# Two narrow attentions put into one block each: what is cleared on which engine, in which order projections and values are made, and where the output projection stands

## The edit

Each call now has two blocks, `normalise` and one for all the rest. `normalise` takes a function for GpSimd, which clears `queries_in` and makes and spreads the constant rows of `keys_in`; before, GpSimd cleared `queries_in` and VectorE did the rest in the attention's block. The memsets of `strip_hi` and `strip_lo` go from VectorE to GpSimd, to the start of the second block. The first projections are issued ahead of the values, with values of 2, 2 and 4 tiles behind the first, second and third. In the loop the reciprocals, sums and products of a finished half come later: 9 steps behind `READ` in place of 4 in D, 7 in place of 4 in B. The output projection of the first sequence stands behind the loop, ahead of the reciprocals of the last half, and only the second sequence's stands behind them; the last product on GpSimd is done in two parts. `yt_hi` and `yt_lo` lie in the space of `keys_in` and `queries_in`.

```diff
-def normalise(core, src, norm, eps, rms_eps=None, weight_dram=None, ahead=None, keep=None):
...
+
+        @block.gpsimd
+        def _(pool):
+            if beside is not None:
+                beside(pool, made)
...
-    AHEAD, PLACED, SPLIT, GAP = (26, 10, 20, 2) if shape.keys_each else (12, 6, 10, 1)
+    AHEAD, PLACED, SPLIT = (26, 10, 20) if shape.keys_each else (12, 6, 10)
+    INVERT, GAP = (9, 2) if shape.keys_each else (7, 1)
...
+            def prepare(pool, made):
+
+                G = nc.gpsimd
+                G.iota(row[:, :], pattern=[[0, 1]], base=0, channel_multiplier=1).then_inc(made, 1)
+                G.memset(queries_in[:, :, :, :, :].bitcast(F32), 0.0)
+                pool.wait_ge(made, 1)
+                G.tensor_copy(second[:, :], row[:, :]).then_inc(made, 1)
+                pool.wait_ge(made, 2)
+                for a in range(2):
+                    G.tensor_scalar(ones[:, a:a + 1], second[:, :], 6.0 * W + 1.0 + a, None, ALU.subtract).then_inc(made, 1)
+                pool.wait_ge(made, 4)
+                G.tensor_scalar(second[:, :], second[:, :], 4.0 * W - 0.5, None, ALU.subtract).then_inc(made, 1)
+                G.tensor_tensor(ones[:, :], ones[:, :], ones[:, :], ALU.mult).then_inc(made, 1)
+                pool.wait_ge(made, 6)
+                G.tensor_tensor(second[:, :], second[:, :], second[:, :], ALU.mult).then_inc(made, 1)
+                G.tensor_scalar(ones[:, :], ones[:, :], 1.0, None, ALU.is_equal).then_inc(made, 1)
+                pool.wait_ge(made, 8)
+                G.tensor_scalar(second[:, :], second[:, :], 4.0 * W * W, -1.0, ALU.is_gt, ALU.mult)
+                for s in range(SLOTS):
+                    G.tensor_copy(keys_in[:, s, :], ones[:, s % 2:s % 2 + 1].to_broadcast([P, TOK]))
+
+            normalise(core, x, "ln", 1e-5, ahead=load, beside=prepare)
...
-            STEPS = ALL_TILES + LEAD + PV + READ + 6 * GAP + 4
+            STEPS = ALL_TILES + LEAD + PV + 2
+            EARLY = PRE + STAGED
+            LAM_BANKS = (SB, SB + 1, OB, OB + 1)
+            OUT_BANKS = (SB, SB + 1, PB, TB + 2, TB, TB + 1, OB, OB + 1)
+            PIECE = TOK // 4
+            yt_hi = place_in(keys_in[:, :, :], ROWS, 0, OT, TOK)
+            yt_lo = place_in(queries_in[:, :, :, :, :].rearrange("p s u r n -> p (s u r) n"), ROWS, 0, OT, TOK)
...
+            def early(step, value):
+
+                for n in range(EARLY):
+                    step(n)
+                    for t in v_tiles(n):
+                        value(t)
...
@@ -1948,12 +1953,11 @@
...
+                take_outputs(HALVES - 1)
...
-                G.iota(row[:, :], pattern=[[0, 1]], base=0, channel_multiplier=1).then_inc(made, 1)
-                G.memset(queries_in[:, :, :, :, :].bitcast(F32), 0.0).then_inc(padded, 1)
...
+                for strip in (strip_hi, strip_lo):
+                    G.memset(strip[:, :].bitcast(F32), 0.0).then_inc(cleared, 1)
+                pool.wait_ge(cleared, 4)
+                for strip in (strip_hi, strip_lo):
+                    G.memset(strip[:, ZEROS:].rearrange("p (n d) -> p n d", d=STRIP)[:, :, 2 * W:2 * W + 1].bitcast(F32),
+                             1.0).then_inc(strips_clear, 1)
+
...
-                def multiply(u):
-
+                def multiply(u, k=0, parts=1):
+
+                    cols = slice(k * SEQ // parts, (k + 1) * SEQ // parts)
                     pool.wait_ge(added, u + 1)
-                    pool.wait_ge(inverted, 4 * (u + 1))
-                    G.tensor_tensor(whole(u), whole(u), sums[:, :], ALU.mult).then_inc(combined, 1)
+                    pool.wait_ge(inverted, 4 * u + 4 * (k + 1) // parts)
+                    G.tensor_tensor(whole(u)[:, cols], whole(u)[:, cols], sums[:, cols], ALU.mult).then_inc(combined, 1)
...
-                        if s == finished(u) + READ + 4:
+                        if s == finished(u) + READ + INVERT:
                             add(u)
-                        if s == finished(u) + READ + 5 + 4 * GAP:
+                        if s == finished(u) + READ + INVERT + 1 + 4 * GAP:
                             multiply(u)
+                add(HALVES - 1)
+                for k in range(2):
+                    multiply(HALVES - 1, k, 2)
...
+                    nc.scalar.activation(hi, src, ACT.Identity).then_inc(w_hi_ready, 1)
+                early(take_early, high_value)
...
+                for n in range(4):
+                    if wlam_d is not None:
+                        act.wait_ge(weighed, n + 1)
+                    else:
+                        act.wait_ge(combined, HALVES - 1 if n < 2 else HALVES + n - 2)
+                    act.wait_ge(st_done, ALL_TILES)
+                    nc.scalar.activation(yt_hi[:, :, piece(n)], y[:, 0:OT, piece(n)], ACT.Identity).then_inc(yt_hi_ready, 1)
...
-                dve.wait_ge(made, 1)
...
-                settle(dve)
-                for s in range(SLOTS):
-                    done = V.tensor_copy(keys_in[:, s, :], ones[:, s % 2:s % 2 + 1].to_broadcast([P, TOK]))
-                done.then_inc(padded, 1)
-                for strip in (strip_hi, strip_lo):
-                    V.memset(strip[:, :].bitcast(F32), 0.0)
-                settle(dve)
-                for strip in (strip_hi, strip_lo):
-                    V.memset(strip[:, ZEROS:].rearrange("p (n d) -> p n d", d=STRIP)[:, :, 2 * W:2 * W + 1].bitcast(F32), 1.0)
-
...
+                for n in range(2):
+                    if wlam_d is not None:
+                        weigh(n)
+                for n in range(2):
+                    low_output(n)
+                for k in range(4):
+                    invert(HALVES - 1, k)
+                for t in range(TPB):
+                    update(t)
+                for n in range(2, 4):
+                    if wlam_d is not None:
+                        weigh(n)
+                for n in range(2, 4):
+                    low_output(n)
+                for t in range(TPB, NT):
+                    update(t)
...
+                def value(t):
+                    pe.wait_ge(w_ready, 1)
+                    if t >= TDEEP:
+                        pe.wait_ge(v_ready, t - TDEEP + 1)
+                    for c in range(DC):
+                        last = mm3(nc, v_bank(t), core.xt(c, t * P, P), (wv_hi[:, c, :], wv_lo[:, c, :]),
+                                   start=c == 0, stop=c == DC - 1)
+                    last.then_inc(v_done, 1)
+
...
+                early(project_early, value)
+                if wlam_d is not None:
+                    pe.wait_ge(w_ready, 2)
+                    for k in range(OT * BATCH):
+                        weight(k)
...
-                for t in range(NT):
-                    pe.wait_ge(ready, t * PIECES // NT + 1)
+                    pe.wait_ge(yt_ready, t // 2 + 1)
+                    if t == TPB:
+                        pe.wait_ge(o_saved, BANDS * HALVES)
                     for c in range(OT):
                         toks = slice(t * P, (t + 1) * P)
-                        last = mm3(nc, ps[:, t, 0:D], (yt_hi[:, c, toks], yt_lo[:, c, toks]),
+                        last = mm3(nc, ps[:, OUT_BANKS[t], 0:D], (yt_hi[:, c, toks], yt_lo[:, c, toks]),
                                    (wo_hi[:, c, :], wo_lo[:, c, :]), start=c == 0, stop=c == OT - 1)
                     last.then_inc(out_done, 1)
```

More of the change, by code:

```diff
@@ L135, in _, with normalise @@
             sp.wait_ge(stored, 16)
-def normalise(core, src, norm, eps, rms_eps=None, weight_dram=None, ahead=None, keep=None):
+def normalise(core, src, norm, eps, rms_eps=None, weight_dram=None, ahead=None, keep=None, beside=None):
     nc, u, ps = core.nc, core.u, core.ps
@@ L1623, in narrow_attention @@
         y = mem.sb("y", [ROWS, TURNS, TOK])
-        lam = mem.sb("lam", [P, OT, TOK])
+        lam = mem.sb("lam", [P, OT, TOK]) if wlam_d is not None else None
         wo_hi = mem.sb("wo_hi", [ROWS, OT, D], F32R)
         wo_lo = mem.sb("wo_lo", [ROWS, OT, D], F32R)
-        with Stage(core) as st:
[L1629 to L1657, removed]
@@ new lines, in narrow_attention @@
+        ws_hi = mem.sb("ws_hi", [P, DC, STAGED + (0 if shape.keys_each else 1), P], F32R)
+        ws_lo = mem.sb("ws_lo", [P, DC, STAGED + (0 if shape.keys_each else 1), P], F32R)
+        upper = mem.sb("upper", [P, SEQ], F32R)
+        spare = core.u[:, :, :].rearrange("p t d -> p (t d)").bitcast(F32R).rearrange("p (n k) -> p n k", k=SEQ)
+        kh, kl, q = spare[:, 0, :], spare[:, 1, :], spare[:, 2:2 + TILES, :]
+        keys_in = mem.sb("keys_in", [P, SLOTS, TOK], F32R)
+        queries_in = mem.sb("queries_in", [P, PAIRS, QUERIES, TILES, SEQ], F32R)
@@ new lines, in narrow_attention @@
+        strip_hi = mem.sb("strip_hi", [P, ZEROS + NT * SLOTS * STRIP], F32R)
+        strip_lo = mem.sb("strip_lo", [P, ZEROS + NT * SLOTS * STRIP], F32R)
+        grown = mem.sb("grown", [P, WIDE, SEQ])
+        narrow = mem.sb("narrow", [P, 2, TPB - WIDE, (TPB - WIDE) * P])
```

(179 more changed lines are left out.)

32 lines of the change are left out of this document (17 added, 15 removed).

## The program it belongs to

```python
# layer B: 4 heads of keys and values shared by 16 heads of queries, window of 128
q = (hidden @ Wq).reshape(B, S, 16, 16); k = (hidden @ Wk).reshape(B, S, 4, 16); v = ...
scores = q @ k^T / sqrt(16) + alibi + sliding, causal; w = softmax(scores)
out = (w @ v) @ Wo
# layer D: two sets of queries, a gate
q = concatenate([heads(x @ Wq1), heads(x @ Wq2)]); k2, v2 = repeat(heads(x @ Wk), 2), repeat(heads(x @ Wv), 2)
p = softmax(causal(q @ k2^T * scale)); y = p @ v2; y1, y2 = y[:, :16], y[:, 16:]
lam = sigmoid(x @ Wlam)
out = (y1 - lam * y2) @ Wo
x = x + out
```

## Where the time went without the edit

| what | before |
|---|---|
| median of 3 runs | 2455.66 us (2454.51 to 2457.99) |
| the profiled execution's own time | 2450.27 us |
| its span | 2448.5 us |
| granted TensorE clock, mean | 0.887 |
| PE busy | 1964.7 us, 80% |
| VectorE, ScalarE, GpSimd busy | 55%, 46%, 32% |
| B: normalise starts, values start on PE, projections start, first score, last update of `x` | 587.9, 599.7, 627.2, 647.25, 856.2 us |
| D: normalise starts, values start on PE, projections start, first score, last update of `x` | 1952.7, 1965.25, 1995.1, 2017.1, 2378.7 us |
| D: last transfer of `rest` lands, last block starts on VectorE | 2362.6, 2367.7 us |

### Its profile

The page is one execution under the profiler, slowest core; times in us unless marked ns, Lnnn a source line. Parts: engine busy times, 40 slices in busy tenths (PEclk is TensorE's granted clock), DMA queues, the critical chain, the costliest instruction groups (busy, mean ns, idle before and its releaser), DMA issues. The chain is left out here.

```text
span 2448.5 us, 36793 instructions
## 1 busy us (share of the span) xinstructions
PE 1964.7 (80%) x11757; PEld 1605.6 (66%) x11757; DVE 1348.0 (55%) x3436; ACT 1116.2 (46%) x2902; POOL 785.1 (32%) x891
## 2 busy tenths in 40 slices
PE   2699997895588569999699499999988649888946
PEld 1568885795377547878489488788876336566633
DVE  6676776224455367677612465566664446565543
ACT  1245554121255225555322377777773126666731
POOL 0344442330155235444133000000003104566631
PEclk6799998897699679999799799999999868899977
DMA  0200001992122020000299200000000112323211
GB/s 25 95 1 1 1 1 35 318 331 89 27 60 55 25 95 1 1 1 1 74 319 325 69 14 14 13 13 13 21 1 26 46 21 43 67 60 74 56 37 41
DMA packets 108245, 153.73 MB, mean 63 GB/s; under 512 B 13422, under 2 KB 65940, under 8 KB 107572
## 3 DMA queue, kind: packets, MB, share of 16 engines
q1 hardware_dynamic: 101492, 137.60, 19.1%
q0 software_dynamic: 4416, 12.06, 1.3%
q10 hardware_dynamic: 2176, 2.10, 0.3%
HBM read 118.76 MB, written 19.20 MB: 56 GB/s over the span
## 5 line engine op out<-in xcount | busy, mean ns | idle before, releaser
L1970 POOL TENSOR_TENSOR pt_lo<-grown,pt_hi 128x256 fp32r<-128x256 f32 (+2 forms) x288 | 260.1, 918 | 229.9 <-ACT pt_hi L2035 228.2
L845 POOL TENSOR_TENSOR prob<-prob,share 128x128 f32<-128x128 f32 (+3 forms) x256 | 184.7, 721 | 268.6 <-DVE share L899 267.7
L2134 DVE TENSOR_REDUCE shift<-ps 128x1 f32<-128x256 f32 (+3 forms) x384 | 168.9, 447 | 156.3 <-PE ps L2224 155.2
L940 ACT ACTIVATE pt_hi<-ps 128x128 fp32r<-128x128 f32 (+3 forms) x256 | 112.1, 438 | 217.8 <-PE ps L994 217.4
L2219 PE MATMUL ps<-keys_in,queries_in 128*128 128x256 f32 (+3 forms) x384 | 138.6, 363 | 74.7 <-DVE shift L2134 47.4
L892 DVE TENSOR_REDUCE shift<-ps 128x1 f32<-128x128 f32 (+3 forms) x256 | 125.1, 489 | 127.1 <-PE ps L986 120.0
L2029 ACT ACTIVATE grown<-ps 128x256 f32<-128x256 f32 (+2 forms) x288 | 129.0, 448 | 131.5 <-PE ps L2248 128.4
L984 PE MATMUL ps<-kt,qt 128*128 128x128 f32 (+3 forms) x512 | 184.7, 443 | 0.4 <-ACT prob L931 0.4
L1536 PE MATMUL ps<-xt,up 128*128 128x128 f32 x1472 | 175.5, 278 | 0.0
L1536 PEld LDWEIGHTS ps<-xt,up 128*128 128x128 f32 x1472 | 171.8, 195 | 0.2
L2510 POOL TENSOR_TENSOR prob<-prob,share 128x512 f32<-128x512 f32 x32 | 35.8, 1119 | 405.7 <-DVE share L2663 405.7
(11 more groups left out here) (473 smaller groups left out, 5562.0 us busy)
## 6 DMA issues: line engine op xcount, KB each, us to landing
up<-in_L_ffn_w SPq DMA_DIRECT2D x92, 512.0 KB, 6.0
dn<-in_L_ffn_w SPq DMA_DIRECT2D x46, 512.0 KB, 5.1
outs<-o SPq DMA_DIRECT2D x24, 240.0 KB, 2.6
wq<-in_L_ffn_wq SPq DMA_DIRECT2D x2, 2048.0 KB
wo<-in_L_ffn_wo SPq DMA_DIRECT2D x2, 2048.0 KB, 15.8
given<-rows SPq DMA_DIRECT2D x4, 1024.0 KB
queries_in<-u SPq DMA_DIRECT2D x16, 256.0 KB
queries_in<-u SPq DMA_DIRECT2D x8, 512.0 KB
```

The costliest lines, as they stand in the source:

```text
L845: nc.gpsimd.tensor_tensor(prob[:, d, 0:keys(n)], prob[:, d, 0:keys(n)], share[:, d, :].to_broadcast([P, keys(n)]), ALU.mult).then_inc(p_no ...
L1970: G.tensor_tensor(pt_lo[halves(n)], grown[:, n % TPB, 0:queries_of(tile(n)[2])], pt_hi[halves(n)].bitcast(F32), ALU.subtract).then_inc(pt_ ...
L2134: V.tensor_reduce(shift[:, g % 2, n % GROUP:n % GROUP + 1], ps[:, SB + s_use(n) % 2, 0:keys], axis=AX, op=ALU.max, negate=True).then_inc(s ...
```

## Measured

Run time went down by 2.6%.

The changed kernel takes 2389.07 us (median of 4 runs, 2386.62 to 2398.79) where the kernel before takes 2455.09 us (median of 4). The medians are 66 us apart. The ratio is 0.9738, with a 95% interval of 0.9709 to 0.9768, which is 2.6% less. The profiled execution of the changed kernel took 2398.79 us with a span of 2396.7 us; it was the longest of the four, so its span is 52 us shorter than before and not 66.

What follows compares the result with a forecast made beforehand. It took single-step chains to bound the heads, TensorE the loops, and the last transfer and projections B's end; 46 + 25 + 15 = 86 us off the median gave 2370 us, between 2345 and 2400.

Steps and rivals of the forecast that it cites:

- Heads: Starts of B and D: first projection moves to about where the values started, values fill the chain's gaps; net 46 us.
- The term that was too small: Head of D: the same form as B's 27.5 us, from 1965.25 to 1995.1 us, worth about 26 us.
- The deduction of 4 us in each call: Heads: estimated 4 us taken off per call for GpSimd blocking VectorE and for a late end of normalise.
- Loops: Loops of B and D: later reciprocals hide VectorE's waits for transfers; 17 us in D, 8 in B, together 25.
- Five steps later: Loop of D: five steps at about 1.3 us each hide VectorE's 4.7 us wait at each of 7 finished halves.
- Tails: Ends of B and D: half of the eight projections move into idle time; 11 us in B, 4 in D, together 15.
- The clock: Loops of B and D: TensorE, without rests, granted say 0.73 for 0.887, 100 us longer, 2470 us; slower given 0.03.

## Review

### Why the prediction was right in direction and range, and where it missed

The main cause of the 66 us (2455.09 to 2389.07) is the two heads: from the first statistics of the layer norm to the first score, B went from 59.3 us to 34.0 and D from 64.4 to 36.4, 53 us together. Two parts of the change make nearly all of that. With the clears put back to the start of the second block, mostly on VectorE, and all else as changed, the heads were 26 us longer together and the kernel took 2411.56 us. With the values put back ahead of the first projections, and all else as changed, the heads were 20 us longer and the kernel took 2407.66 us. Some 7 us are left for the joined blocks and for overlap between the parts; that remainder was not isolated. The two tails gave 13 us more, which no run isolates either, and the loops lost 5.

The forecast was 2370 us, in a range of 2345 to 2400, from 46 us of the heads, 25 of the loops and 15 of the tails. Point by point:

- **Heads, 46 us forecast, 53 measured.** The mechanism was right: the clears on VectorE stood ahead of the first projection, and the values fit into the gaps of the chain up to the first score. The term that was too small is D's. The time from the start of the values (1965.25 us) to that of the projections (1995.1) was put at 26 us, where it is 29.9, and no reason was given for the difference. The deduction of 4 us in each call for GpSimd's work beside VectorE was nearly right: the first projection now starts 3.0 us (B) and 3.3 us (D) later behind the first statistics than the values did. Nearly all of that is eight `u<-x` operations of the layer norm, which took 5.55 us in place of 2.67 while GpSimd's four casts into `keys_in` ran (4.20 us); with the casts back in the other block they took 2.67 again. The chain from projection to first score was 0.9 us (B) and 1.4 us (D) shorter than before, where it was forecast to stay.
- **Loops, 25 us forecast, 5 us lost.** This is the step that failed: "Five steps later ... is enough to hide 4.7. I count 17 us in D and 8 in B". VectorE's 4.7 us at each finished half did go away in D, but they had not been a loss by themselves. Beside them ran a second wait with the same cause. The shifts of the next group, two small transfers of 8 KB without which TensorE can't go on with its scores, are issued right behind the three 256 KB transfers of the finished half, and their packets move only when those have gone: 5.7 us after the issue, where it is 1.3 us with nothing ahead. Before, 31.4 us of TensorE's waits in D stood under the maxima and 4.3 under the shifts; after, 19.0 and 22.6. With the later reciprocals alone in the kernel before, the waits changed hands in the same way (16.6 and 21.4) and the time stayed, 2452.63 us beside 2450.64. With the three transfers (and the work on what they bring) moved five steps later in the changed kernel, behind the shifts, TensorE's waits for the shifts in D fell from 21.1 to 1.4 us and the kernel took 2331.92 us beside 2384.84 on the same chip. So the transfers ahead of the shifts held the loop of D. How much of it is the queue and how much the DMA engines behind it is open: with the shifts issued by ScalarE they were issued 1.3 to 1.9 us later, in 4 of 16 groups their packets still waited for large ones, and the kernel took 2407.24 us.
- **Tails, 15 us forecast, 13 measured.** B gave 11.6 of 11: from the reciprocals of the last half to the last update of `x` it is 17.2 us for 28.3. Most of it is four output projections of 2.6 us that now lie ahead. D gave 1.5 of 4. There, too, four of the eight projections lie ahead, but from the first of those left to the last update it still took 5.5 us, where all eight had taken 7.5: TensorE was granted a clock of 0.53 in that stretch and 0.79 before. The list on VectorE from the reciprocals to that first projection was 0.6 us shorter (8.0 for 8.6), and the reciprocals started 1.1 us later behind the loop, waiting for the last transfer.
- **The clock.** The way in which the time could have ended higher was that TensorE, with fewer rests, is granted less clock. No run shows that for the loops. In the loop of D the mean clock was 0.90 before the change, 0.93 and 0.90 in two traces of the changed kernel, and 0.96 with the fewest waits, once the transfers stood behind the shifts.

The sum of 86 us was 20 too high: the loops missed by 30, the heads gave 7 more than forecast and the tails 2 less. The range held because its upper end lay 30 us above the forecast and the heads made up for part of the loops. With the mechanism of the loops wrong, that is partly luck.

### What to carry to other kernels

When an engine's wait for a transfer is moved out of the way, look for what else hangs on the same transfer: small transfers issued right behind large ones in the same queue are a second wait that the first one covers. Order a queue by who needs the data first, and issue the large transfers behind the small urgent ones; moving only the consumer gained nothing in the kernel before (ratio 1.0007), and moving the issue with it in the changed kernel was worth 53 us. At a block's start, clear tiles beside the statistics on an idle engine, and put matmuls that nobody needs soon into the gaps of the chain that somebody does.

### What the runs showed of the hardware that was not expected

- A wait of TensorE can cost more than its length. After 3.6 us of waiting for the shifts in the loop of D the granted clock was 0.50 for at least 4.6 us, where it had been 1.00. In another trace of the changed kernel, behind a wait of 3.92 us, a 128x512 matmul at first still took 0.48 to 0.50 us, and 1.1 us after the wait the clock was 0.50 for 3.4 us and such a matmul took 0.63. Not every wait did this: around one of 2.48 us that ended at 2248.70 us of that trace the clock stayed at 1.00 from 2220.5 to 2281.0. Over the whole loop, the same 1,678 matmuls took 295.6 us at a mean clock of 0.90, 289.6 at 0.93, and 277.1 at 0.96.
- Small transfers issued right behind large ones in one queue waited for them: 32 packets of 512 bytes moved their first 5.7 us after the issue, behind three transfers of 256 KB, and 1.3 us after it with nothing ahead.
- GpSimd's casts from one SBUF tile to another slowed VectorE's `tensor_scalar` between SBUF tiles from 2.67 us to 5.55 for eight of them. Four of the eight took 0.40 us as before, and the four that ran beside the four casts took 1.12 each, as long as a cast (1.09). The statistics (`BATCH_NORM_STATS2`, 2.71 us for eight) were not slowed beside GpSimd's memset of 3.50 us, 2.71 us in both kernels. The Trainium skill, page "SBUF — State Buffer", section "SBUF: two separate sides", says that GpSimd and VectorE share a pair of ports, and that of two operations that need it the one that starts first holds it for its whole length. The trace agrees with that for these casts, and a `tensor_scalar` on a single column, which took 2.75 us beside such a memset in the kernel before, looks like the same.
- GpSimd needed 3.57 us to clear a strip of 128x4176 where VectorE needed 3.54. Beside it, VectorE's split of `wo` took 1.22 us, as it did without. So such a clear can go to either, as long as VectorE has nothing at that time that such a clear holds up.
